# Cross-attention octets of a gated two-layer block: weighted products in two blocks, no zero products, maximum added behind the fifth score

### What is the reference?

```python
def _L1_xattn_ref(target, source, target_mask, source_mask, Wq, bq, Wk, bk, Wv, bv):
    ...
    dot = jnp.einsum('bhdt,bhds->bhts', q, k) / math.sqrt(HEAD_DIM)
    mask = target_mask[:, :, :, None] * source_mask[:, :, None, :]
    dot = mask * dot - (1.0 - mask) * NEG
    amap = jax.nn.softmax(dot, axis=-1) * mask
    out = jnp.einsum('bhts,bhds->bhdt', amap, v)
    return out.reshape(b, HEADS * HEAD_DIM, t)
...
    x = x + jnp.tanh(g_xattn[1]) * _L1_xattn_ref(_layernorm(x, axis=-1), ctx_2048, ...)
    x = x + jnp.tanh(g_ffn[1]) * _L1_ffn_ref(_layernorm(x, axis=-1), ...)
```

### Which lines change?

`weigh(o)` becomes `weigh(o, a)`, a block for each half of the octet's heads. The block for heads 0 to 3 follows score 7 of the same octet, that for heads 4 to 7 stands where the whole product stood, behind score 2 of the next. The eight products per octet with the tile of zeros go, and the tile and its clearing with them. `add_max` of the next octet moves from behind score 5 (and the logits in the last octet) to behind score 4, with ScalarE's copy and the bank turns to match. `max_pair` number 3 moves ahead of score 7. `pv_done` now counts two per octet. VectorE's emptying of bank 6 moves from behind the second maximum of an octet to behind the first, the reciprocal from behind the third to behind the fourth.

```diff
--- before.py
+++ after.py
@@ -80,7 +80,6 @@
         negm = sb("negm", [128, 2, 2, 4, 2])
         identr = sb("identr", [128, 128], f32r)
         W3P = sb("W3P", [128, 2, 128])
-        nought = sb("nought", [128, 32])
         dc = sb("dc", [128, 2, 32])
         rc = sb("rc", [128, 2, 32])
         osb = sb("osb", [128, 2, 4, L])
@@ -187,10 +186,10 @@
             return 4 * g + a
 
         def use_of_max(o):
-            return 9 * o - 2 if o else 0
+            return 9 * o - 3 if o else 0
 
         def use_of_score(o, i):
-            return 9 * o + 1 + i + i // 6
+            return 9 * o + 1 + i + i // 5
 
         def turn_bank(use):
             return (4, 5, 7)[use % 3]
@@ -428,8 +427,8 @@
             def exp_head(o, i):
 
                 act.wait_ge(S["e_ps"], 8 * o + i + 1)
-                if i == 0:
-                    need(act, "pv_done", o - 1)
+                if i % 4 == 0:
+                    need(act, "pv_done", 2 * o - 3 + i // 4 if o > 1 else 0)
                 act.activation(PR[o % 2][i], PS[:, turn_bank(use_of_score(o, i)), :], ACT.Exp).then_inc(S["p_done"], 1)
 
             def take_q2(o):
@@ -443,9 +442,9 @@
                 for i in range(4):
                     exp_head(o, i)
                 exp_head(o, 4)
-                exp_head(o, 5)
                 if o + 1 < NO:
                     take_q2(o + 1)
+                exp_head(o, 5)
                 exp_head(o, 6)
                 exp_head(o, 7)
                 if o == NO - 1:
@@ -561,8 +560,7 @@
 
                 for r in range(2):
                     pool.memset(VZ[r].rearrange("p k g a c -> p (k g a c)"), 0.0).then_inc(S["vz_zero"], 1)
-                pool.memset(nought[:, :], 0.0).then_inc(S["vz_zero"], 1)
-                pool.wait_ge(S["vz_zero"], 3)
+                pool.wait_ge(S["vz_zero"], 2)
                 for r in range(2):
                     for s in range(2):
                         half = VZ[r].rearrange("p k g (e s) c -> p (k g e) s c", s=2)
@@ -570,7 +568,7 @@
 
             def spread_v(b):
 
-                need(pool, "pv_done", 2 * b - 2)
+                need(pool, "pv_done", 4 * b - 4)
                 for s in range(2):
                     dst = VZ[b % 2].rearrange("p k g (e s) c -> p (k g e) s c", s=2)[:, :, s, HD1 * s:HD1 * s + HD1]
                     src = VA[:, 2 * b:2 * b + 2, :].rearrange("p k (m s d) -> p (k m) s d", s=2, d=HD1)[:, :, s, :]
@@ -877,7 +875,7 @@
 
             def take_ov(b):
 
-                dve.wait_ge(S["pv_done"], 2 * b + 2)
+                dve.wait_ge(S["pv_done"], 4 * b + 4)
                 need(dve, "od_out", 32 * (b - 1))
                 dve.tensor_copy(OV[b % 2], PS[:, 6, :]).then_inc(S["ov_done"], 1)
 
@@ -897,9 +895,9 @@
                 for p in range(4):
                     if o + 2 < NO:
                         maximum(o + 2, p)
-                    if o % 2 == 0 and o > 0 and p == 1:
+                    if o % 2 == 0 and o > 0 and p == 0:
                         take_ov(o // 2 - 1)
-                    if o % 2 == 0 and o > 3 and p == 2:
+                    if o % 2 == 0 and o > 3 and p == 3:
                         reciprocal_of(o // 2 - 2)
                 if o == NO - 3:
                     for r in range(2):
@@ -1165,10 +1163,12 @@
                 octet, at = (use - 3 - 1) // 9, (use - 3 - 1) % 9
                 if use < 3:
                     pe.wait_ge(S["q_done"], 4)
-                elif use == 3 or at == 6:
+                elif at == 5 and octet == NO - 1:
+                    pe.wait_ge(S["p_done"], 8 * octet + 3)
+                elif use == 3 or at == 5:
                     pe.wait_ge(S["q2_done"], octet + 2)
                 else:
-                    pe.wait_ge(S["p_done"], 8 * octet + at + (1 if at < 6 else 0))
+                    pe.wait_ge(S["p_done"], 8 * octet + at + (1 if at < 5 else 0))
 
             def add_max(o):
 
@@ -1197,24 +1197,19 @@
                               Q2[rows, o % 2, a, :], start=True, stop=True)
                 last.then_inc(S["e_ps"], 1)
 
-            def weigh(o):
+            def weigh(o, a):
 
                 b, first = o // 2, o % 2 == 0
-                if first:
+                if first and a == 0:
                     pe.wait_ge(S["vz_done"], 2 * b + 2)
-                    pe.wait_ge(S["vz_zero"], 7)
+                    pe.wait_ge(S["vz_zero"], 6)
                     need(pe, "ov_done", b)
-                pe.wait_ge(S["p_done"], 8 * o + 8)
+                pe.wait_ge(S["p_done"], 8 * o + 4 * a + 4)
                 c = slice((o % 2) * L, (o % 2 + 1) * L)
-                for a in range(2):
-                    for k in range(2):
-                        for g in range(4):
-                            last = mm(PS[32 * g:32 * g + 32, 6, c], VZ[b % 2][:, k, g, 2 * (o % 2) + a, :], PR[o % 2][4 * a + g][:, k * L:(k + 1) * L],
-                                      start=(first and a == 0 and k == 0), stop=False, skip_group_check=True)
                 for k in range(2):
                     for g in range(4):
-                        last = mm(PS[32 * g:32 * g + 32, 6, c], nought[:, :], PR[o % 2][4 + g][:, k * L:(k + 1) * L],
-                                  start=False, stop=(not first and k == 1), skip_group_check=True)
+                        last = mm(PS[32 * g:32 * g + 32, 6, c], VZ[b % 2][:, k, g, 2 * (o % 2) + a, :], PR[o % 2][4 * a + g][:, k * L:(k + 1) * L],
+                                  start=(first and a == 0 and k == 0), stop=(not first and a == 1 and k == 1), skip_group_check=True)
                 last.then_inc(S["pv_done"], 1)
 
             stay_warm(3, 12)
@@ -1244,19 +1239,20 @@
                 ahead(0)
                 score(o, 2)
                 if o > 0:
-                    weigh(o - 1)
+                    weigh(o - 1, 1)
                 score(o, 3)
                 ahead(1)
                 score(o, 4)
-                score(o, 5)
+                if o + 1 < NO:
+                    add_max(o + 1)
                 if between:
                     between()
-                if o + 1 < NO:
-                    add_max(o + 1)
+                score(o, 5)
                 ahead(2)
                 score(o, 6)
+                ahead(3)
                 score(o, 7)
-                ahead(3)
+                weigh(o, 0)
 
             for o in range(NO - 1):
                 octet(o)
@@ -1340,7 +1336,7 @@
             turn_x(0)
             pe.wait_ge(S["router_in"], 32)
             octet(NO - 1, lambda: logits(0))
-            weigh(NO - 1)
+            weigh(NO - 1, 1)
             pe.wait_ge(S["cbt_zero"], 3)
             pe.wait_ge(S["xtl_done"], 1)
             pe.wait_ge(S["p_done"], 8 * NO)
```

### What did one profiled run look like?

The page is one execution under the profiler, slowest core; times in us unless marked ns, Lnnn a source line. Parts: engine busy times, 40 slices in busy tenths (PEclk is TensorE's granted clock), DMA queues, the critical chain, the costliest instruction groups (busy, mean ns, idle before and its releaser), DMA issues.

```text
span 437.2 us, 7124 instructions
## 1 busy us (share of the span) xinstructions
PE 387.6 (89%) x2677; PEld 267.9 (61%) x2682; DVE 284.0 (65%) x437; ACT 170.8 (39%) x307; POOL 132.1 (30%) x153
## 2 busy tenths in 40 slices
PE   6999999686769989898988897598999999999995
PEld 4634446242245656555654456476888888888884
DVE  5999998987695768684866544357545454545455
ACT  4400016543224757565755142133532442342321
POOL 2775977504300110212245411240330330140100
PEclk9899999799965999999999689889999999999999
DMA  8644222702250011111111300210220130030002
GB/s 278 215 73 140 53 100 98 289 0 85 105 185 1 9 31 40 39 46 34 40 38 52 111 1 21 62 67 0 79 92 1 42 105 21 16 110 0 0 1 96
DMA packets 22459, 30.39 MB, mean 70 GB/s; under 512 B 5016, under 2 KB 15520, under 8 KB 22304
## 3 DMA queue, kind: packets, MB, share of 16 engines
q1 hardware_dynamic: 21424, 29.48, 20.9%
q10 hardware_dynamic: 1008, 0.54, 0.4%
HBM read 20.31 MB, written 3.41 MB: 54 GB/s over the span
## 4 chain that ended last, share of the span: by engine, by line
PE 61%; DVE 21%; DMA 6%; issue 4%; POOL 2%; ACT 2%; SPq 1%; DVEq 0%; POOLq 0%
PE PS L1212 7%; PE PS L1302 6%; PE PS L1303 6%; PE PS L1304 6%; DVE negm L875 4%; PE PS L1159 3%; PE PS L1320 3%; PE PS L1319 3%; PE PS L1318 3%; PE PS L1216 3%; PE PS L1109 3%; PE PS L1196 2%; PE PS L1058 2%; PE PS L1059 2%; PE PS L1062 2%
## 5 line engine op out<-in xcount | busy, mean ns | idle before, releaser
L875 DVE TENSOR_REDUCE negm<-PS 128x4 f32<-128x1024 f32 x64 | 75.2, 1214 | 34.7 <-PE PS L1159 34.6
L633 POOL TENSOR_TENSOR KS<-C,QS 128x768 fp32r<-128x768 f32 x17 | 31.3, 1846 | 114.8 <-ACT QS L470 114.8
L483 ACT ACTIVATE QS<-osb 128x512 fp32r<-128x512 f32 x34 | 21.5, 632 | 90.8 <-DVE osb L968 90.8
L1302 PE MATMUL PS<-HI,QS 128*128 128x512 f32 x136 | 54.0, 397 | 0.0
L1303 PE MATMUL PS<-LO,QS 128*128 128x512 f32 x136 | 53.8, 395 | 0.0
L1304 PE MATMUL PS<-HI,KS 128*128 128x512 f32 x136 | 53.4, 393 | 0.0
L965 DVE TENSOR_TENSOR KVP<-KVP,PS 128x512 f32<-128x512 f32 x34 | 23.3, 685 | 45.5 <-PE PS L1304 45.4
L433 ACT ACTIVATE KVP<-PS 128x512 f32<-128x512 f32 x64 | 34.3, 606 | 34.5 <-PE PS L1196 34.4
L1196 PE MATMUL PS<-Q,KS 32*128 32x256 f32 x256 | 42.9, 346 | 0.3
L1318 PE MATMUL PS<-QS 128*128 128x256 f32 x136 | 39.2, 288 | 3.1 <-DVE KS L975 3.1
L1319 PE MATMUL PS<-KS,QS 128*128 128x256 f32 x136 | 39.0, 287 | 0.0
(11 more groups left out here) (200 smaller groups left out, 737.2 us busy)
## 6 DMA issues: line engine op xcount, KB each, us to landing
C<-wpack_in SPq DMA_DIRECT2D x17, 448.0 KB, 3.2
KS<-KVP SPq DMA_DIRECT2D x12, 256.0 KB, 2.7
T<-kpad_in SPq DMA_DIRECT2D x16, 128.0 KB, 3.0
QS<-HI SPq DMA_DIRECT2D x8, 256.0 KB, 2.6
od_dram<-T SPq DMA_DIRECT2D x16, 128.0 KB
X<-x_in SPq DMA_DIRECT2D x2, 512.0 KB, 5.2
VA<-ctxT_in SPq DMA_DIRECT2D x1, 1024.0 KB, 8.5
C<-ctx_in SPq DMA_DIRECT2D x1, 1024.0 KB, 6.1
```

Of the source, the lines that this page charges most:

```text
L875: dve.tensor_reduce(negm[:, o % 2, p // 2, g:g + 2, :], banks(g, 2).rearrange("p (g h s) -> p g h s", g=2, h=2), AX.X, ALU.max, negate=Tru ...
L1302: mm(o, WHI[r][:, c], xh[:, k, :, :], start=(k == 0), stop=False)
```

### What were the times without the change?

| what | value |
|---|---|
| time, median of 3 | 439.72 us (439.17 to 440.3) |
| the profiled execution's own time | 439.26 us |
| its span | 437.2 us |
| mean granted TensorE clock | 0.945 |
| busy over the span | TensorE 387.6 us (89%), VectorE 284.0 us (65%), ScalarE 170.8 us (39%) |
| octets | from about 128 us to about 262 us of the span |
| chain that ended last | TensorE 61%, VectorE 21%; line 1212 alone 7%, line 1216 3% |

### What did the forecast say?

The prediction took a round shared by TensorE and VectorE, 7.05 us per octet, as the bound; 14 us from 14 full octets and 3 us from the last two gave 439.7 - 17 = 422.5 us, range 416 to 429.

### Faster or slower?

The edit saved 5.3% of the run time.

The changed kernel took 421.69 us (median of four runs, 414.48 to 426.42) against 439.75 us for the kernel before. The ratio is 0.947, with a 95% interval of 0.940 to 0.954; it is formed from the two runs with the higher granted clock, as the four times follow that clock: 414.48 us at a mean of 0.950, 419.69 at 0.939, 423.68 at 0.931 and 426.42 at 0.907. The profiled execution is that of 423.68 us, with a span of 421.5 us, so what follows explains 15.7 us between two spans (437.2 before), and says nothing of why the other executions were up to 9 us faster.

What follows compares the result with a forecast made beforehand.

Steps and rivals of the forecast that it cites:

- 1.0 us saved in each of 14 octets: Full octets: each was to fall from 7.05 us to 6.0 to 6.1 us, saving 14 us in all.
- 3 us in the last two: Last two octets, which wait for the first batches' normalisation and the router: 3 us more saved, one block falling into a wait.
- nothing lost behind them: Experts' stage behind the octets: it was only to start earlier, with no time lost.
- their 0.86 us per octet: Zero products on TensorE, all on the chain: removing 0.86 us in each of 16 octets saves 13.8 us.
- the case that nothing else was gained: Milder miss: the in-order queue blocks on the maxima's banks, only the zero products' time is gained, 426 us.
- the prediction's own strongest counter-case: TensorE, less densely busy, held at 1.2 GHz through most octets: about 455 us; slower was given 0.06.
- The new floor: Least time per octet after the change: about 5.4 us for VectorE, about 5.8 for TensorE.
- TensorE's term: TensorE's own work per octet: 6.27 us busy less 0.86 plus the switch, about 5.8 us.
- the second switch: Added drain and switch between the two kinds of product on TensorE, estimated at 0.2 to 0.4 us.
- VectorE's floor: VectorE's work per octet: four maxima of 1.21 us plus half a copy and half a reciprocal, about 5.4 us.

### Why was the prediction right in the sum and wrong in its parts?

The prediction was 422.5 us (416 to 429), and the median was 421.69. It added 1.0 us saved in each of 14 octets, 14 us, and 3 us in the last two, with nothing lost behind them (439.7 - 17 is 422.7, stated as 422.5). The profiled execution gave 22.6 us up to the last octet and lost 6.9 behind: the sum held because two errors went against each other, and that is luck. The fastest execution, 414.48 us, lies below the range.

**Main cause.** TensorE no longer waits inside an octet, neither for VectorE's maxima and its emptying of the output's bank nor for ScalarE's exponentials. Its busy time over 142 to 212 us rose from 63.8 to 70.0 of 70 us, the octet at the full clock fell from 7.05 to 5.43 us, and the clock stayed up. Two things bring this about, the new order (weighted products in two blocks, the maximum's addition a score earlier, and the smaller moves beside them) and the absent zero products:

| kernel | octet at the full clock, us | granted clock, 142 to 212 us | median, us |
|---|---|---|---|
| before | 7.05 | 0.98 | 439.7 |
| zero products left out, old order | 6.20 | 0.76 | 439.4 |
| the same, addition behind score 4 | 6.08 | 0.87 | 432.2 |
| new order, zero products kept | 6.25 | 1.00 | 430.5 |
| the whole change, but addition behind score 5 | 5.61 | 1.00 (152 to 212 us) | 423.1 (one run) |
| the whole change | 5.43 | 1.00 | 421.7 |

The new order alone gives 9 us by the medians of the table (ratio to the kernel before, timed beside it, 0.973, interval 0.966 to 0.980), and the zero products' removal another 9 on top of it (0.947, interval 0.940 to 0.954), but nothing in the old order (ratio 0.999, interval 0.995 to 1.003). Within the order the cut carries more than the moved addition: with the zero products gone and the addition in its old place, the cut takes the octet from 6.20 to 5.61 us, and the move from there to 5.43. The first of these steps holds the cut together with two smaller moves (a fourth product for the maxima issued one score earlier, VectorE's emptying of the output's bank one maximum earlier and its reciprocal one later); what they are worth alone was not tried.

**The zero products: right in an octet, wrong as a gain of its own.** The prediction took their 0.86 us per octet as gained wherever they are left out, 13.8 us in all, and named 426 us for the case that nothing else was gained. At the full clock the octet did fall by 0.85 us. But with the old order kept the kernel took 439.4 us: the granted clock over the octets fell from 0.98 to 0.76, and an octet of 9.14 us stood beside one of 6.20; the mean clock of all ten runs was 0.894 to 0.910, against 0.923 to 0.950 before. This is the prediction's own strongest counter-case, a TensorE held at 1.2 GHz through many octets. It was priced at 455 us for the whole change and did not come there; a part of it came when the zero products alone were left out.

**The new floor: TensorE's term was too large.** I took TensorE's 6.27 us of busy time in an octet less 0.86 for the zero products, added 0.2 to 0.4 for the second switch and set 5.8, the upper end, and 0.2 to 0.3 of remaining waits made it 6.0 to 6.1. Measured: 5.43 in all. No wait was left on the chain, and the second block cost 0.14 (two of 1.00 against one of 1.86). The sum with that, 6.27 - 0.86 + 0.14 = 5.55, is still 0.12 too long. A likely reason, which no run isolates, is that the busy time of before held the tails of products that ran out ahead of waits. Two records of 256 columns together span 0.39 us (first row, kernel after), though the shortest of them is shown for 0.27 (second row, kernel before):

```profile
194.03 0.39 PE L1157 MATMUL PS<-KS,QS 32*128 32x256 f32 x2
```

```profile
L1196 PE MATMUL PS<-Q,KS x256: 271/379/579, 127.9 to 256.3; 32*128 32x256 f32 x128
```

So they start 0.12 us apart, and the last one before a wait adds a tail that no following product would have felt. The Trainium skill (TensorE: Matmul & The Clock Gate, Single matmul latency) gives (398 + N)/2.4 ns at the full clock for a single bf16 product over the whole array, by estimate 272 ns at N = 256; the 271 ns of the shortest record, an f32 product over 32 rows, agrees. VectorE's floor, put at 5.4, did not bind: busy for 65.4 of 70 us, it needed 5.08 per octet. That 5.4 lies so near the measured octet is chance. So the octets gave 22.6 us where 14 had been forecast for them.

**Behind the octets: the wrong sign in the profiled execution.** I forecast 3 us more from the last two octets and nothing lost in the experts' stage. In the profiled execution of 423.68 us the last octet grew from 16.95 to 20.25 us and the experts' stage from 175.4 to 179.0, 6.9 us given back. What the forecast left out is the granted clock. TensorE stood idle between 216.7 and 220.4 us but for one product, as it waited for the normalised rows; at 221 us the clock fell to 0.50 and stayed there until 241. The wait and the fall are older than the change: before it the clock fell there too, but came back by 250 us, seven us into the low stretch. The fall goes with the wait. It stood at the wait's end in all seven traces in which the wait was left as it is, and with the wait filled by products of no use (one trace) the clock held for more than six us of the last octet. The 20 us do not follow from it: with the same wait unfilled and only the maximum's addition put back behind score 5 the last octet took 13.75 us, and with the wait filled 14.67. So this step of the forecast missed in the profiled execution, and whether it misses in all is not known: the execution of 414.48 us, without a trace, had a mean clock of 0.950 where this one had 0.931. By an estimate from these means and the two spans it spent about 17 us less at the low level, which would be worth about 8.5 of the 9.2 us between them.

**What stays open.** Why the clock falls without the zero products in the old order. TensorE's busy share does not tell: at the full clock it is 6.27 of 7.00 us with them and 5.56 of 6.20 without, 0.90 both times, and with the addition moved TensorE was busy for 69.5 of 70 us and was still granted only 0.87. The Trainium skill (TensorE: Matmul & The Clock Gate, What's actually happening) says that the gate is set by how busy the array has been of late. The traces do not contradict it, but the profile's busy time cannot stand for that measure, as these figures show. What kind of product keeps the clock up was not tried. Open too is how long the clock stays low once it has fallen, why one run in four still took 422 us with the wait filled, and whether filling it pays at all: 413.4 us against 421.7 in the medians, but with overlapping intervals (0.925 to 0.944 and 0.940 to 0.954).

### What carries over to other kernels?

A long block of one kind of product starves the engines that live on the other kind; cut it into pieces and lay them where the consumers still have a buffer full, and check on the chain of waits that only one engine is left on it (here 7.05 to 5.43 us). Work that computes nothing may be what keeps TensorE's clock up: take it out together with the waits around it, and look at the granted clock over the stage before counting its busy time as gained. When a stage gets much faster, look behind it for the first wait that did not shrink, as the clock may fall there (here to 0.50 in seven traces of seven), and take more than one trace before you price the low stretch that follows (the last octet took 13.75 to 21.21 us).

### What was not expected of the hardware?

- Leaving out 128 products of zeros (0.86 us per octet at the full clock) brought the granted clock over 70 us from 0.98 to 0.76 and left the time as it was, 439.4 us against 439.7.
- A TensorE that the profile shows busy for 69.5 of 70 us was granted 0.87, one that it shows busy for 56.8 of 60 us (the whole change, but with the addition behind score 5) 1.00.
- After about 3.7 us almost without products the clock fell to the 1.2 GHz level and stayed there for 20 us, although TensorE was busy for 18.70 of 18.70 us in it. With the same wait and the addition behind score 5 it fell at 227 us and was back by 231.
